# Attention and a routed expert layer: the routing of the last elements moved in among the expert tiles

## The chip, the cores and the metric

One core of one Trainium2 chip runs the kernel. The metric is the device time of one execution in microseconds (us).

## The reference, cut to what matters

```python
# x, ctx: 16 elements of 256 rows of 256 (float32); attention with 16 heads of 16
x = x + tanh(g_xattn) * attention(layernorm(x), ctx, ctx, Wq, bq, Wk, bk, Wv, bv)
xn = layernorm(x)
probs = softmax(xn @ router)                  # 8 experts
w, idx = top_k(probs, 2); w = softmax(w)      # two experts for each row
ffn = sum over the two: w * (silu(xn @ gate[e]) * (xn @ up[e])) @ down[e]
x = x + tanh(g_ffn) * ffn
```

The 4096 rows each go to two of eight experts.

## The kernel before, in words

The program has two stages. **Attention** runs in steps `Step(i, c)`, one for each of the 16 elements, with lead-in and lead-out steps. Within a step there are 16 places h, one for each head, and each engine's function `one` says what that engine does at each place. One step works on several elements at once: `step` is the element in its softmax and values, `post` (the one before) gets its gated heads, residual `x1` and second layer norm `xn`, `late` (two before) gets `xn` transposed and multiplied with the router (logits), and `route` (three before) gets its routing. Routing one element means: on DVE the top logit and its subtraction (h = 0, L955, L960), the choice of two experts (h = 2 to 9, L984 to L1006), two small weights steps (h = 12, 13), and the rows of the table (h = 15, L1029 to L1055); on ACT two exponentials (h = 1, L796, and h = 11, L816); on PE the ranks (h = 14, L1490 to L1494); on POOL four indirect DMAs that scatter the entries into the DRAM table `expert_rows` (L674). `base` counts the rows of each expert so far, so the elements are routed in order.

Elements are numbered 0 to 15 here (B = 16). `steps` runs the steps up to c = 16 (L340). So the routing of element 12 lies in step 15 and that of element 13 in step 16. Steps 17 and 18 are taken apart and placed behind expert tiles: element 14 is spread behind tiles 0 to 2, and element 15 behind tiles 2 to 5 (L855 to L862, L1290 to L1308, L1565 to L1571, and L698 to L701 for POOL).

**Experts** run in 71 tiles of 128 rows, eight to a turn, nine turns. For each tile, SP loads the 128 table entries (`info`, L526), POOL gathers the rows of `normed_rows` by them (`gather`, L597), PE transposes them into bank 0 (`rows_in_t`, L1324), ACT and DVE split them in a high and a low part (`rows_out`, L734 and L1261), PE makes gate and up with 12 matmuls (L1521), ACT the silu (L839), DVE the product (L1270), PE transposes it (L1540), ACT copies it (L846), PE multiplies with the down weights (L1531, one tile later), DVE weighs the result (L1277) and POOL adds it into the output (`scatter`, L687). On PE the order for tile n is gate and up of n, `rows_in_t(n + 1)`, down of n - 1, `hidden_t(n)`. On POOL it is `gather(n + AHEAD)`, `scatter(n)`. There are four `rows_in` buffers (NX = 4) and eight of `row_info`.

The first 16 tiles hold only rows of elements 0 to 11. Their plan (which expert, which table rows) is made on DVE by `early_plan` in step 15 at h = 7 (L1150), once element 11 has been counted. Then SP's `early_info` (L528) waits for the plan and for the table entries of elements 0 to 11, and loads the first AHEAD infos. POOL's `early_gathers` (L602) issues the first AHEAD gathers. In POOL's step 15 they stand behind the residual and the norm of element 14 (`add_x`, L637, and L619 to L628) and ahead of the four scatters of element 12. SP in step 15 then stores `x1` of element 14, loads the 4 MB of down weights (L507) in four DMAs and then the further infos up to number 7. The plan of the other 55 tiles (`late_counts`, `late_experts`, `late_plan`) is made behind tiles 5, 6 and 7. PE needs it from turn 2 on (L1578), SP from tile 16 on (L541).

The expert weights are split into a high part on ACT and a low part on DVE in 16 pieces, placed by hand (`HI_AT`, `LO_AT`). PE waits for all of them before tile 0 (L1574, L1575). ACT's `rows_out(0, 0)`, at h = 12 of step 16, also waits for `xn` of element 14, because `rows_hi` lies on memory that `x1` used; much of the expert stage's memory lies on buffers of attention in this way.

## Time and profile before

| | us |
|---|---|
| median of 3 runs (lowest to highest) | 829.43 (828.64 to 830.14) |
| the profiled execution | 836.34 |
| its span | 834.6 |

The rest of the profile is in the rows below. Times in it count from the start of the span. PE is TensorE matmul, PEld its weight load, DVE VectorE, ACT ScalarE, POOL GpSimd, SP SyncE. A line with an "x" count merges that many instructions. "Idle before" says how long the engine had been idle and what released it. PEclk is the granted TensorE clock as a share of 2.4 GHz.

### The profile page before, as it was taken

Reading aid. Unit: us, or ns where it says so; the run is one execution under the profiler, and the core shown is the slowest. Engines: PE = TensorE matmul, PEld = TensorE weight load, DVE = VectorE, ACT = ScalarE, POOL = GpSimd, SP = SyncE. Lnnn points to the kernel's source line nnn. Section 1 sums busy time; section 2 is a strip of 40 time slices with the busy share of each in tenths; the row PEclk is TensorE's granted clock in tenths of the full one; section 3 lists DMA queues with packets and bytes.
Section 4 is the critical chain, followed back from the end, with each engine's and each line's share of the span. In section 5 each row is a group of like instructions: output and inputs, shape, how many; then the busy total and the mean of one; then the engine's idle time right before and its main releaser. Section 6 shows DMA issues by size and latency. Waiting matters only on the chain.

```text
span 834.6 us, 17681 instructions
## 1 busy us (share of the span) xinstructions
PE 734.1 (88%) x4806; PEld 552.4 (66%) x4807; DVE 469.9 (56%) x1488; ACT 424.3 (51%) x758; POOL 380.0 (46%) x419
## 2 busy tenths in 40 slices
PE   3379999989898999988759779999999999999996
PEld 2256666556566666644347658888888887888884
DVE  4167889979797999988875442222223232222221
ACT  2228888958687888886835313232323222222221
POOL 4422333545354554434373544444444444444452
PEclk9689999999899999998859889999999999999999
DMA  4477888987778877773193333333333333333232
GB/s 133 134 185 209 233 240 237 140 200 153 174 185 178 175 178 193 188 188 101 39 255 50 29 36 52 51 51 51 50 50 50 50 48 50 48 52 48 45 58 32
DMA packets 84998, 96.41 MB, mean 116 GB/s; under 512 B 21104, under 2 KB 72304, under 8 KB 84944
## 3 DMA queue, kind: packets, MB, share of 16 engines
q1 hardware_dynamic: 68976, 77.06, 38.0%
q0 software_dynamic: 15680, 18.69, 15.0%
q8 instruction: 27, 0.44, 0.3%
q14 instruction: 27, 0.22, 0.2%
q10 hardware_dynamic: 288, 0.00, 0.0%
HBM read 64.83 MB, written 30.88 MB: 115 GB/s over the span
## 4 chain that ended last, share of the span: by engine, by line
PE 61%; issue 9%; ACT 8%; DMA 7%; DVE 6%; POOL 2%; SPq 1%; another core or an unknown queue 0%; POOLq 0%; ACTq 0%; DVEq 0%
PE bank L1521 22%; PE bank L1531 14%; ACT work L769 4%; PE bank L1335 4%; PE bank L1394 4%; PE bank L1342 4%; DMA work<-split_k 4%; PE bank L1540 3%; PE bank L1357 3%; PE bank L1371 3%; DMA rows_in<-normed_rows,row_info 2%; ACT work L791 2%; PE bank L1324 2%; DVE maxes L1071 1%; DMA out_rows<-y_sb,row_info 1%
## 5 line engine op out<-in xcount | busy, mean ns | idle before, releaser
L1071 DVE TENSOR_REDUCE maxes<-bank 128x2 f32<-128x512 f32 x256 | 172.7, 678 | 45.8 <-PE bank L1371 43.5
L687 POOL DMA_INDIRECT out_rows<-y_sb,row_info x71 | 112.5, 1584 | 179.4 <-DVE y_sb L1277 159.0
L791 ACT ACTIVATE work<-bank 128x512 f32<-128x512 f32 x256 | 152.8, 603 | 66.6 <-PE bank L1394 60.8
L1270 DVE TENSOR_TENSOR silu<-silu,bank 128x512 f32<-128x512 f32 x71 | 48.9, 688 | 183.6 <-PE bank L1521 178.4
L1531 PE MATMUL bank<-w_dn,hid_t 128*128 x568 | 137.8, 387 | 0.8 <-ACT hid_t L846 0.8
L1521 PE MATMUL bank<-hi,rows_hi 128*128 x284 | 118.0, 416 | 4.7 <-issue 4.6
L1371 PE MATMUL bank<-work 96*128 96x256 bf16 x512 | 101.2, 280 | 22.1 <-DMA work<-split_k 12.9
L1531 PEld LDWEIGHTS bank<-w_dn,hid_t 128*128 128x128 f32 x568 | 104.8, 195 | 12.7 <-issue 1.0
L1521 PE MATMUL bank<-hi,rows_lo 128*128 x284 | 112.0, 394 | 0.0
L1521 PE MATMUL bank<-w_lo,rows_hi 128*128 x284 | 111.7, 393 | 0.0
L1394 PE MATMUL bank<-work 112*128 112x256 bf16 x512 | 101.0, 280 | 9.4 <-ACT work L791 9.3
L846 ACT COPY hid_t<-bank 128x512 f32<-128x512 f32 x71 | 41.6, 586 | 130.4 <-PE bank L1540 130.4
L614 POOL TENSOR_TENSOR work<-work 128x512 bf16<-128x512 f32 x32 | 37.0, 1156 | 121.2 <-ACT work L754 117.4
L597 POOL DMA_INDIRECT rows_in<-normed_rows,row_info x71 | 71.6, 1009 | 21.6 <-issue 20.4
L1394 PEld LDWEIGHTS bank<-work 112*128 112x128 bf16 x512 | 42.8, 101 | 53.4 <-issue 18.7
L1335 PE MATMUL bank<-work 128*128 128x256 f32 x256 | 75.1, 426 | 1.6 <-ACT work L830 1.6
L1277 DVE TENSOR_SCALAR y_sb<-bank,row_info 128x256 f32<-128x256 f32 x71 | 34.4, 484 | 70.6 <-DMA out_rows<-y_sb,row_info 46.3
L1371 PEld LDWEIGHTS bank<-work 96*128 96x128 bf16 x512 | 46.3, 99 | 41.9 <-DVE maxes L1071 17.1
L839 ACT ACTIVATE silu<-bank 128x512 f32<-128x512 f32 x71 | 42.5, 598 | 61.9 <-PE bank L1521 61.0
L674 POOL DMA_INDIRECT expert_rows<-entry,slots x64 | 64.1, 1002 | 19.6 <-issue 19.2
L1357 PE MATMUL bank<-work 128*32 128x256 f32 x1024 | 72.4, 397 | 0.6 <-ACT work L791 0.6
L734 ACT CAST rows_hi<-bank 128x256 fp32r<-128x256 f32 x71 | 26.4, 372 | 81.5 <-PE bank L1324 81.5
(147 smaller groups left out, 1132.3 us busy)
## 6 DMA issues: line engine op xcount, KB each, us to landing
work<-in_x SPq DMA_DIRECT2D x32, 256.0 KB, 6.3
work<-in_ctx_t SPq DMA_DIRECT2D x32, 256.0 KB, 5.0
split_k<-work SPq DMA_DIRECT2D x16, 384.0 KB, 3.5
...
```

Of the source, the lines that this page charges most:

```text
L597: nc.gpsimd.indirect_dma_start(out=rows_in[k][:, :], out_offset=None, in_=rows_from(normed, number), in_offset=bass.IndirectOffsetOnAxis(a ...
L674: nc.gpsimd.indirect_dma_start(out=table[:, :], out_offset=bass.IndirectOffsetOnAxis(ap=slots[k][:, n:n + 1], axis=0), in_=entry[k][:, n, ...
L687: nc.gpsimd.indirect_dma_start(out=rows_from(out, number), out_offset=bass.IndirectOffsetOnAxis(ap=row_info[w][:, 0:1].bitcast(U32), axis= ...
L791: nc.scalar.activation(probs[h % NPROB], st_bank[h % 2][:, :], ACT.Exp, scale=float(HD) ** -0.5).then_inc(exp_done, 1)
L1071: nc.vector.tensor_reduce(maxes[:, v // 8, (v // 4) % 2, 2 * (v % 4):2 * (v % 4) + 2], s_bank[v % 2][:, :].rearrange("p (h s) -> p h s", h ...
L1270: nc.vector.tensor_tensor(silu[n % 2][:, :], silu[n % 2][:, :], gu_bank[n % 2][1][:, :], ALU.mult).then_inc(hid_ready, 1)
L1335: i = nc.tensor.matmul(to[:, c * S:(c + 1) * S], w_qk[t][:, dt, c, :], of[:, dt, :], start=dt == 0, stop=dt == DT - 1)
L1357: i = nc.tensor.matmul(pv_bank[STRIP * s:STRIP * (s + 1), (g % 2) * S:(g % 2 + 1) * S], v_aug[el.turn()][:, kt, h, :], probs[h % NPROB][:, ...
L1371: i = nc.tensor.matmul(s_bank[v % 2][:, (h - h0) * S:(h - h0 + 1) * S], q_st[k][0:KROWS, h, j * P:(j + 1) * P], k_st[k][0:KROWS, h, :], st ...
L1394: i = nc.tensor.matmul(st_bank[h % 2][:, kt * S:(kt + 1) * S], k_st[k][0:KROWS + MAXROWS, h, kt * P:(kt + 1) * P], q_st[k][0:KROWS + MAXRO ...
L1521: i = nc.tensor.matmul(gu_bank[n % 2][g][:, :], rows[n % 2][:, dt, :], w[:, bass.ds(expert * F, F)], start=dt == 0 and m == 0, stop=dt == ...
L1531: i = nc.tensor.matmul(bank[4][:, 0:D], hid_t[n % 2][:, ft, :], w_dn[:, ft, bass.ds(expert * D, D)], start=ft == 0, stop=ft == FT - 1)
```

## The change

The last steps are taken apart further. `one` gets an argument `kept`: "route" keeps only the routing part of a step, "rest" everything but it. `steps` ends at step 14, and steps 15 to 18 are written out by hand on each engine.

The routing of elements 12 to 15 is finished behind expert tiles 0, 3, 6 and 9 in turn (rows on DVE, then four scatters on POOL). Between those lie the parts of each element: for element 14 the transposes of `xn` behind tile 1, the logits behind tile 2, the first exponential behind tile 3; for element 15 behind tiles 4, 5 and 6. The choices of elements 13, 14 and 15 come behind tiles 1, 4 and 7, their second exponentials, weights and ranks behind tiles 2, 5 and 8. The late plan moves to tiles 9, 10 and 11. AHEAD goes from 3 to 4. POOL's `early_gathers` comes first in its step 15, and DVE's `early_plan` moves from h = 7 to h = 1. On DVE `rows_out(0, 0)` now comes before the heads and the residual of element 15. The transposes and logits of element 13 go to bank 3, those of elements 14 and 15 to bank 7 (`bank_c`). `y_sb` and `rows_lo` change their places in memory, and with that DVE's wait on `xn_out[0]` before tile 1's `weigh` is gone. Turn 1 is unrolled on ACT and DVE.

The hunks left out repeat the `kept` lines on ACT, DVE and PE, use `xn_bank` and `logits_at` where the banks were named before, and take out the old call of `early_gathers`.

```diff
--- before.py
+++ after.py
@@ -178,7 +178,7 @@
...
         NW = 8
-        AHEAD = 3
+        AHEAD = 4
         U = 8
@@ -259,11 +259,11 @@
...
         rows_hi = [sb(f"rows_hi{k}", [P, DT, P], F32R) for k in range(2)]
-        y_sb = [sb(f"y_sb{k}", [P, D]) for k in range(2)]
+        sb("first_normed", [P, QT, D])
         silu = [sb(f"silu{k}", [P, F]) for k in range(2)]
         hid_t = [sb(f"hid_t{k}", [P, FT, P]) for k in range(2)]
-        sb("first_residual", [P, QT, D])
         rows_lo = [sb(f"rows_lo{k}", [P, DT, P], F32R) for k in range(2)]
+        y_sb = [sb(f"y_sb{k}", [P, D]) for k in range(2)]
@@ -327,6 +327,7 @@
...
+        NOWHERE = Step(0, -9)
         FIRST, LAST = 5, B - 6
@@ -337,7 +338,7 @@
...
                     one(Step(i, FIRST + c))
-            for c in range(LAST + 1, B + 1):
+            for c in range(LAST + 1, B - 1):
                 one(Step(0, c))
@@ -372,6 +373,16 @@
...
             return isinstance(el.i, int) and el.c == B - 1
+
+        def xn_bank(el):
+
+            if isinstance(el.i, int) and el.c == B - 3:
+                return bank[3]
+            return bank_c if isinstance(el.i, int) and el.c >= B - 2 else bank_a
+
+        def logits_at(el):
+            first = 2 * QT * E if isinstance(el.i, int) and el.c >= B - 2 else 0
+            return xn_bank(el)[:, first:first + QT * E]
@@ -534,7 +545,8 @@
...
             steps(sp, one)
-            one(Step(0, B + 1))
+            for c in range(B - 1, B + 2):
+                one(Step(0, c))
@@ -606,8 +618,14 @@
...
-            def one(step):
+            def one(step, kept="all"):
                 lead, prep, post, route = step.to(4), step.to(3), step.to(-1), step.to(-3)
+                if kept == "route":
+                    step = lead = prep = post = NOWHERE
+                if kept == "rest":
+                    route = NOWHERE
+                if isinstance(step.i, int) and step.c == B - 1:
+                    early_gathers()
@@ -676,6 +692,8 @@
...
             steps(pool, one)
+            one(Step(0, B - 1), "rest")
+            one(Step(0, B), "rest")
@@ -695,10 +713,8 @@
...
                     scatter(n % 2, n % NW, U * i + n)
-                    if first and n == 2:
-                        one(Step(0, B + 1))
-                    if first and n == 5:
-                        one(Step(0, B + 2))
+                    if isinstance(i, int) and U * i + n in (0, 3, 6, 9):
+                        one(Step(0, B - 1 + (U * i + n) // 3), "route")
@@ -814,15 +834,11 @@
...
                         nc.scalar.activation(edge_e[:, :], edge[:, :], ACT.Exp).then_inc(route_exp, 1)
-                    if isinstance(step.i, int) and step.c == B and h == 12:
-                        act.wait_ge(x1_out[0], 16 * B // 2)
-                        act.wait_ge(xn_ready, QT * (B - 1))
-                        rows_out(0, 0)
                     if late.live() and h == 13:
...
                             act.wait_ge(logit_ps, late.count(1, 0))
-                        nc.scalar.copy(xn_t.rearrange("p t s -> p (t s)"), (bank_c if last_element(late) else bank_a)[:, :]).then_inc(xn_t_sb, 1)
+                        nc.scalar.copy(xn_t.rearrange("p t s -> p (t s)"), xn_bank(late)[:, :]).then_inc(xn_t_sb, 1)
                     if lead.live() and h == 14:
@@ -852,18 +868,24 @@
...
                     hidden_out(n, number)
-                    if isinstance(i, int) and i == 0 and n == 0:
-                        one(Step(0, B + 1), (13,))
-                    if isinstance(i, int) and i == 0 and n == 1:
-                        one(Step(0, B + 1), (11,))
-                    if isinstance(i, int) and i == 0 and n == 2:
-                        one(Step(0, B + 2), (1,))
-                    if isinstance(i, int) and i == 0 and n == 4:
-                        one(Step(0, B + 2), (11,))
-
-            one(Step(0, B + 1), (1,))
+                    if isinstance(number, int) and number in (1, 4):
+                        one(Step(0, B + number // 4), (13,), "rest")
+                    if isinstance(number, int) and number in (2, 5, 8):
+                        one(Step(0, B + number // 3), (11,), "route")
+                    if isinstance(number, int) and number in (3, 6):
+                        one(Step(0, B + number // 3), (1,), "route")
+
+            one(Step(0, B - 1), range(11))
+            one(Step(0, B - 1), range(11, H), "rest")
+            one(Step(0, B), (3, 4), "rest")
+            act.wait_ge(x1_out[0], 16 * B // 2)
+            act.wait_ge(xn_ready, QT * (B - 1))
+            rows_out(0, 0)
+            one(Step(0, B - 1), (11,), "route")
+            one(Step(0, B), (1,), "route")
             turn(0, False)
-            with act.Fori(1, TURNS - 1) as i:
+            turn(1, False)
+            with act.Fori(2, TURNS - 1) as i:
                 turn(i, False)
@@ -1023,8 +1044,8 @@
...
                         dve.wait_ge(rank_ps, route.count(1, 1))
-                        if last_element(route.to(1)):
-                            dve.wait_ge(logit_ps, B)
+                        if isinstance(route.i, int) and B - 3 <= route.c < B - 1:
+                            dve.wait_ge(logit_ps, route.c + 2)
                         ranks = bank_c[:, 0:QT * E].rearrange("p (j e) -> p j e", e=E)
@@ -1147,7 +1168,7 @@
...
                             route_rows(n)
-                    if isinstance(step.i, int) and step.c == B - 1 and h == 7:
+                    if isinstance(step.i, int) and step.c == B - 1 and h == 1:
                         early_plan()
@@ -1283,33 +1304,34 @@
...
                         rows_out(n + 1, number + 1)
-                    if first and n == 1:
-                        dve.wait_ge(xn_out[0], 16 * B // 2)
                     if not (first and n == 0):
                         weigh(n - 1, number - 1)
-                    if first and n == 0:
-                        one(Step(0, B + 1), range(2, 10))
-                    if first and n == 1:
-                        one(Step(0, B + 1), (12, 13))
-                    if first and n == 2:
-                        one(Step(0, B + 1), (15,))
-                        one(Step(0, B + 2), (0,))
-                    if first and n == 3:
-                        one(Step(0, B + 2), range(2, 10))
-                    if first and n == 4:
-                        one(Step(0, B + 2), (12, 13))
-                    if first and n == 5:
-                        one(Step(0, B + 2), (15,))
+                    if isinstance(number, int) and number in (0, 3, 6, 9):
+                        if number == 0:
+                            one(Step(0, B - 1), (12, 13), "route")
+                        one(Step(0, B - 1 + number // 3), (15,), "route")
+                        if 0 < number < 9:
+                            one(Step(0, B + number // 3), (0,), "route")
+                    if isinstance(number, int) and number in (1, 4, 7):
+                        one(Step(0, B + number // 3), range(2, 10), "route")
+                    if isinstance(number, int) and number in (2, 5, 8):
+                        one(Step(0, B + number // 3), (12, 13), "route")
+                    if isinstance(number, int) and number == 9:
                         late_counts()
-                    if first and n == 6:
+                    if isinstance(number, int) and number == 10:
                         late_experts()
-                    if first and n == 7:
+                    if isinstance(number, int) and number == 11:
                         late_plan()
+            one(Step(0, B - 1), range(12))
+            one(Step(0, B - 1), range(12, H), "rest")
+            one(Step(0, B), (8, 9), "rest")
             rows_out(0, 0)
-            one(Step(0, B + 1), (0,))
+            one(Step(0, B), (10, 11, 13, 14), "rest")
+            one(Step(0, B), (0,), "route")
             turn(0, True, False)
-            with dve.Fori(1, TURNS - 1) as i:
+            turn(1, False, False)
+            with dve.Fori(2, TURNS - 1) as i:
                 turn(i, False, False)
@@ -1441,6 +1467,8 @@
...
                             pe.wait_ge(rest_ready, prep.count(2 * CHUNK, 2 * CHUNK))
+                        elif last_element(post):
+                            pe.wait_ge(heads_gated, post.count(QT, 0))
                         elif route.live():
@@ -1452,8 +1480,6 @@
...
                         maxima_t(nxt, 0)
-                    if isinstance(step.i, int) and step.c == B and h == 10:
-                        rows_in_t(0, 0, 16)
                     if lead.live() and h == 13:
@@ -1469,13 +1495,15 @@
...
                         pe.wait_ge(xn_ready, late.count(QT, QT))
-                        if last_element(late):
-                            pe.wait_ge(rank_used, B - 2)
-                        else:
+                        if xn_bank(late) is bank_a:
                             pe.wait_ge(heads_gated, post.count(QT, 1))
+                        elif xn_bank(late) is bank_c:
+                            pe.wait_ge(rank_used, late.c - 1)
+                            if late.c == B - 1:
+                                pe.wait_ge(route_in, late.to(-1).count(2, 1))
                         for dt in range(DT):
                             for j in range(QT):
-                                i = nc.tensor.transpose((bank_c if last_element(late) else bank_a)[:, dt * S + j * P:dt * S + (j + 1) * P],
+                                i = nc.tensor.transpose(xn_bank(late)[:, dt * S + j * P:dt * S + (j + 1) * P],
                                                         xn[late.turn()][:, j, dt * P:(dt + 1) * P], ident[:, :])
@@ -1485,8 +1513,8 @@
...
                             pe.wait_ge(max_t_sb, step.count(4, 4))
-                        elif step.to(-4).live():
-                            pe.wait_ge(rank_used, step.to(-4).count(1, 1))
+                        elif route.to(-1).live():
+                            pe.wait_ge(rank_used, route.to(-1).count(1, 1))
                         nc.tensor.matmul(bank_c[:, 0:E], earlier[:, :], routed[:, 0, :], start=True, stop=True)
@@ -1553,7 +1581,6 @@
...
                         pe.wait_ge(heads_gated, QT * B)
-                        pe.wait_ge(route_in, 2 * (B - 2) + 1)
                     gate_up(n, number, expert)
@@ -1561,14 +1588,21 @@
...
                         down(n - 1, number - 1, before)
+                    if first and n == 0:
+                        pe.wait_ge(route_in, 2 * (B - 3) + 1)
                     hidden_t(n, number)
-                    if first and n == 0:
-                        one(Step(0, B + 1), (12,))
-                    if first and n == 1:
-                        one(Step(0, B + 1), (15,))
-                        one(Step(0, B + 1), (14,))
-                    if first and n == 4:
-                        one(Step(0, B + 2), (14,))
+                    if isinstance(number, int) and number in (1, 4):
+                        one(Step(0, B + number // 4), (12,), "rest")
+                    if isinstance(number, int) and number in (2, 5):
+                        one(Step(0, B + number // 3), (15,), "rest")
+                    if isinstance(number, int) and number in (2, 5, 8):
+                        one(Step(0, B + number // 3), (14,), "route")
+
+            one(Step(0, B - 1), range(14))
+            one(Step(0, B - 1), (14, 15), "rest")
+            one(Step(0, B), (2, 8), "rest")
+            rows_in_t(0, 0, 16)
+            one(Step(0, B - 1), (14,), "route")
```

## Rows read from the trace of the kernel before

**Rows 1.** Windows: us, busy of PE, PEld, DVE, ACT, POOL, PEclk, DMA share, GB/s.

```profile
434.20:505.20 71.00, 58.70 (x276) 47.51 (x276) 29.62 (x120) 25.15 (x41) 34.65 (x31) 0.88 0.38 42
505.20:834.60 329.40, 316.72 (x1594) 266.05 (x1592) 92.50 (x184) 95.14 (x183) 158.65 (x122) 0.99 0.33 49
```

**Rows 2.** Timeline of PE, 430 to 506: start, us, line, [idle before <-releaser].

```profile
434.21 0.78 PE L1521 MATMUL bank<-hi,rows_hi 128*128 x1
...
440.43 0.60 PE L1478 MATMUL bank<-ident,work 128*128 128x128 f32 x4
440.97 0.49 PE L1521 MATMUL bank<-hi,rows_hi 128*128 x1
...
447.15 0.48 PE L1521 MATMUL bank<-hi,rows_hi 128*128 x1
...
452.28 0.48 PE L1521 MATMUL bank<-hi,rows_hi 128*128 x1
...
458.22 0.49 PE L1521 MATMUL bank<-hi,rows_hi 128*128 x1 [0.21 <-issue]
...
463.58 0.48 PE L1521 MATMUL bank<-hi,rows_hi 128*128 x1
...
472.24 3.62 PE L1531 MATMUL bank<-w_dn,hid_t 128*128 x8
...
476.07 0.47 PE L1521 MATMUL bank<-hi,rows_hi 128*128 x1
...
500.03 0.48 PE L1521 MATMUL bank<-hi,rows_hi 128*128 x1
...
505.17 0.48 PE L1521 MATMUL bank<-hi,rows_hi 128*128 x1
```

**Rows 3.** Chain of waits, 375 to 505: start, us, what.

```profile
423.24 6.99 DMA rows_in<-normed_rows,row_info
...
465.81 5.90 DMA rows_in<-normed_rows,row_info
...
489.63 6.10 DMA rows_in<-normed_rows,row_info
...
500.28 2.76 PE bank L1521 x12
```

**Rows 4.** Timeline of POOL, 360 to 520.

```profile
405.06 1.54 POOL L674 DMA_INDIRECT expert_rows<-entry,slots  x1 [0.31 <-issue]
...
415.78 1.42 POOL L637 TENSOR_TENSOR work<-work 128x256 f32<-128x256 f32 x2 [7.92 <-DVE work L932]
...
421.04 2.02 POOL L628 TENSOR_SCALAR work<-work,rstd,shift 128x256 f32<-128x256 f32 x2 [0.30 <-POOL shift L621]
...
458.87 1.57 POOL L687 DMA_INDIRECT out_rows<-y_sb,row_info  x1 [2.53 <-DVE y_sb L1277]
...
501.29 1.58 POOL L687 DMA_INDIRECT out_rows<-y_sb,row_info  x1 [7.43 <-DVE y_sb L1277]
```

**Rows 5.** Timeline of SP's DMA queue, 400 to 500.

```profile
402.12 0.37 SPq L479 DMA_DIRECT2D normed_rows<-work  x1
413.01 2.62 SPq L526 DMA_DIRECT2D row_info<-expert_rows  x3
...
418.32 6.79 SPq L507 DMA_DIRECT2D w_dn<-in_w_down  x4
```

**Rows 6.** Waits of SP, 395 to 500: in total, times, longest.

```profile
SPq L531 <- DMA expert_rows<-entry,slots: 7.9, 1, 7.9
```

**Rows 7.** Timeline of DVE, 400 to 435.

```profile
404.53 1.22 DVE L379 TENSOR_TENSOR w_lo<-w_gu,hi 128x1024 fp32r<-128x1024 f32 x1
...
411.82 0.17 DVE L1214 CAST plan_row<-t_row 128x16 int32<-128x16 f32 x1
...
427.88 0.25 DVE L922 RECIPROCAL den<-bank 128x16 f32<-128x16 f32 x1
...
431.69 0.22 DVE L901 TENSOR_SCALAR mv<-mv 128x2 f32<-128x2 f32 x1
```

**Rows 8.** Timeline of ACT, 450 to 460.

```profile
453.17 1.28 ACT L796 ACT_TABLE_LOAD   x1
```

30 lines of the change are left out of this document (18 added, 12 removed).

## The prediction

> **What bounds the kernel now.** I read the windows first, to see which stage has room. From 505.20 to the end PE is busy 316.7 of 329.4 us at a granted clock of 0.99 [rows 1]: 61 tiles back to back, which nothing in this change shortens. In the 71.0 us before it, which hold tiles 0 to 9, PE is busy 58.7 us at 0.88. So I read the starts of the tiles in PE's timeline, by the first L1521 of each [rows 2]. A tile that waits for nothing takes 5.13 us (tile 2, 447.15 to 452.28), and ten take 51.3. Tile 0 starts at 434.21 and tile 10 at 505.17, which is 70.96 us. **19.7 us are lost over ten tiles.**
>
> The chain of waits says where. Three gathers stand in it: one ahead of tile 0 (issued at 423.24), one of 5.90 us at 465.81 and one of 6.10 us at 489.63 [rows 3]. The last two are the first gathers after four scatters of a routed element. The scatter of tile 2 starts at 458.87, the four table scatters follow, and the gather of tile 6 starts at 465.81, 6.94 us later [rows 3, 4]. It lands at 471.71. Tile 5 began at 463.58 and its twelve matmuls take about 2.8 us [rows 2, 3], so PE stood from 466.4 to 471.7. Then it ran at the lower clock of 1.2 GHz: the down matmuls took 3.62 us [rows 2]. From tile 5 to tile 6 it took 12.49 us, 7.4 more than 5.13. The clock is about 2 us of that.
>
> Ahead of tile 0, POOL had the infos' rows to hand but was at the norm of element 14 until 423.06 [rows 4]; only then came the gathers. DVE in that time did the choices of element 13, which stand ahead of the heads of element 15 at 427.88 [rows 7].
>
> **The change, part by part.**
>
> *Start of the early gathers.* The plan was ready at 411.99 [rows 7] and the first info left at 413.01 [rows 5], 1.0 us later. At h = 1 the same plan comes some 4 us earlier. Another wait then ends last: the one for the table entries of element 11. SP's store of L479 ends at 402.49, and SP then waited 7.9 us for those entries [rows 5, 6], to 410.4. With the same 1.0 us the first info leaves at 411.4, so the early plan gives 1.6 us, not 4. If the first info is taken to need 2 us (the gather that followed was held by POOL, so the trace gives no tighter value), POOL can gather from 413.4. A table scatter, the nearest like instruction, takes about 1.0 us and 0.3 of issue, and 1.54 at worst [rows 4]. Four gathers end at 418.6, at 420.8 by the worst. I take 418.6. Even at the 7.0 us of the slowest landing [rows 3] the rows of tile 0 are there at 420.4, before PE wants them.
>
> *What is queued behind them on POOL.* The residual of element 14 stood at 415.78 [rows 4] and now starts at about 418.8, 3.0 us later. DVE's second norm statistics wait for it, then POOL's norm, then ACT's `rows_out(0, 0)`. The norm took until 7.3 us after the residual's start [rows 4], so it ends at 426.1. ACT's cast and DVE's `rows_lo` follow in about 1 us. DVE's last weight pieces come out at the same point: what it still has after the statistics is four pieces of 1.2 us and little else, since the routing parts went behind tiles. **Tile 0 starts at 427.2 instead of 434.21: 7.0 us won**, between 8.5 (infos at once) and 4.8 (gathers at 1.54).
>
> The table scatter of 1.54 us began at 405.06, beside a `w_lo` piece of 1.22 us at 404.53 [rows 4, 7]. The Trainium skill, "SBUF — State Buffer", section "Who interferes with whom", says that a VectorE instruction with two SBUF inputs contends with a GpSimd one that reads SBUF, and the one that issues second is blocked. It speaks against the change, which puts four gathers among the pieces. By it up to 1.2 us for each of two gathers would be added and tile 0 would start some 2 us later; the one row agrees in sign and shows about half of that.
>
> *Moved behind tile 0 start.* DVE now does the heads, residual and statistics of element 15 after `rows_lo`. That took from 427.88 to 431.91 with three small weights instructions between [rows 7], so about 3.6 us here, and the top logit 0.4. ACT's first exponential of element 13 waits for that (431.2), then comes the table load for silu, 1.28 us [rows 8], and silu and the product of about 0.6 and 0.7. The product ends at about 434.0. Before, tile 0 took 440.97 - 434.21 = 6.76 us at the lower clock, with 0.54 of it the transposes of L1478 [rows 2], which now lie behind tile 1. I take 7.3 for tile 0, so **tile 1 starts at 434.5**: 0.5 us given back.
>
> The down weights follow the store of element 14's `x1`, so they too are 3.0 us later: 421.3 instead of 418.32 for the first issue. PE first needs them at the end of tile 1's gate and up, at 437.5. They are 4 MB; their issue alone took 6.79 us [rows 5]. I cost this at nothing, covered by tile 0; it would be 1 to 3 us if it were not.
>
> *PE work among the tiles.* Behind tiles 1 and 4 the transposes, 0.5 each. Behind tiles 2 and 5 logits and ranks: tile 1 took 6.18 us with them, so 1.05 each [rows 2]. Behind tiles 3 and 6 the exponential with its two table loads: tile 3 took 5.94, so 0.8 each [rows 2, 8]. Behind tiles 2 and 5 the second exponential is hidden by the logits (tile 2 of before took 5.13 with it). Behind tile 8 it has no cover: 0.8. Sum 5.5 us. DVE's late plan at tiles 9 to 11 is as long as it was at 5 to 7 and leaves five tiles before PE's turn 2: nothing.
>
> *The lead of four.* In steady state the scatter of tile n starts 1.26 us after tile n + 2 (501.29 against 500.03) [rows 2, 4]. With four table scatters behind it the next gather leaves 6.94 later and lands 5.9 to 6.1 after that [rows 3]: 14.2 us after tile n + 2 began. Before, that gather was for tile n + 4, wanted 5.13 + 2.8 = 7.9 after it. Now it is for tile n + 5, wanted at 10.26 + 2.8 = 13.1 plus what else lies on PE between. After tile 0 and tile 3 that is 1.05 + 0.8, and the scatter follows the tile start by 0.5 less, because of the transposes: margin 1.3. After tile 6 it is 0.8: 0.3 late. After tile 9 nothing: 1.1 late. I count 1.4 us of waiting. The bounds are nothing (if the landing is the shorter one) and 4 (two stalls with clock).
>
> **Sum.** Tile 10 starts at 434.5 + 9 x 5.13 + 5.5 + 0.3 = 486.5 instead of 505.17: 18.7 us. The stall after tile 9 takes 1.1 back: 17.6. I take 0.6 for a later rise of the clock in tile 0: **17 us**. The profiled execution spans 834.6 and took 836.34, 6.9 above the median; the span becomes 817.6 and the median of 829.43 becomes 812.4. Both stand for the same work, so I don't scale.
>
> **The rivals.**
>
> *A, smaller gain.* The two short waits are longer than 0.3 and 1.1, and each brings the lower clock for 2 us, as at 472.24 [rows 2]; or POOL's gathers meet the weight pieces and tile 0 starts 2 us later. Two stalls of 3.5 instead of 1.4 together, and 1.5 at the start: 17 - 5.6 - 1.5 gives about 10, so 819.5. For it: the margins are within 1 us of nothing. Against: the landing of 5.9 is the slowest kind shown outside the load of the down weights.
>
> *B, the start doesn't move.* The gathers wait longer for their infos, the residual and norm of element 14 end no earlier than 431, and tile 0 starts at 434 as before. The lead still removes two stalls of 7.4 and about 8: 829.4 - 15.4 + 3.0 (further PE work) + 1.4 = 818.4. Against it: the entries of element 11 had landed by 410.4.
>
> *C, slower.* Routes behind tiles are four now and were two. If the lead of four does not reach POOL's queue, because what decides is the queue of four scatters and not the buffers, each of the four costs what two cost before, about 7.7 us. Place: the gathers after the scatters of tiles 0, 3, 6 and 9. Price: 4 x 7.7 = 30.8 against 15.4, and 3.0 for the further work on PE, less the 7.0 of the start: 829.4 + 11.4 = 841. It decides once a gather behind table scatters needs over 11 us to land (5.13 more than now). Against it: the gather of tile n + 5 stands ahead of that scatter's successor, and its buffer is free long before.
>
> *D, the change doesn't do what it says.* The gathers could be bound to infos that come no earlier, at the start and later, since SP sends infos after the down weights; two stalls stay and only their place moves: 829. Against: an info for tile n + 8 needs only the scatter of tile n.
>
> **Chances.** Forecast 0.63, A 0.18, B 0.11, C 0.05, D 0.03. The range of 8 in 10 goes from 809 (start 1.5 better, no waits) to 820 (A and B). Within 0.2% is about what a measurement can tell, 1.7 us: 0.03. Faster 0.92, slower 0.05.
>
> **What would show it.** The first L597 near 413, with four in a row ahead of the residual L637, and that residual near 418.8: right on the start. L1521 of tile 0 near 427 and of tile 10 near 486.5. Gather waits of L1324 in the chain gone or under 1.5 us; five pairs of table loads among the tiles. It is wrong if PE waits over 3 us at L1324 in tiles 4, 7, 10 or 13, if the first down L1531 waits for `w_dn`, or if tile 0 starts after 430.

## The result, and the profile after

The changed kernel takes **821.6 us** (median of 9 runs, 817.86 to 827.12) against 829.43 (9 runs, 828.05 to 833.45) for the kernel before on the same chip: ratio 0.9891, interval 0.9863 to 0.992. It is 7.8 us faster, where 17 were forecast. The 821.6 lies above the range of 809 to 820.

The profiled execution spans 817.1 us and took 818.88, 17.5 less than the one of before (836.34). That is more than the medians differ, and 8.4 us of it lie ahead of everything that the change touches: the residual of element 13 starts at 394.80 in the trace of before and at 386.38 in this one. The attention steps take a different time from one execution to the next (in four executions on one chip, of e4 to e7 below, that residual starts between 389.72 and 395.31). So every figure below counts from that residual, called **the mark**. From the mark to the start of tile 16 it was 141.91 us, and now it is 133.63: 8.28 us won, which agrees with the medians. From the start of tile 16 to the start of tile 70 nothing changed (282.50 and 282.22).

Windows of the profile after, from tile 0 to 10, from tile 10 to 16, and the rest (columns as in [rows 1]):

```profile
420.00:480.20 60.20, 56.33 (x291) 46.19 (x291) 32.01 (x146) 31.01 (x49) 32.78 (x31) 0.97 0.43 83
480.20:520.00 39.80, 34.98 (x156) 28.27 (x156) 16.16 (x54) 9.50 (x19) 22.04 (x18) 0.91 0.44 50
520.00:817.10 297.10, 285.69 (x1436) 239.85 (x1436) 82.99 (x165) 85.45 (x165) 142.43 (x109) 0.99 0.31 49
```

Tiles 0 to 9 now take 60.2 us at a clock of 0.97; they took 71.0 at 0.88 [rows 1]. But the six tiles behind them take 39.7, where they took 31.5. PE's timeline after shows where (L1549 is the old L1521, L1346 the old L1324, L1559 the down matmuls, once L1531):

```profile
428.21 0.49 PE L1549 MATMUL bank<-hi,rows_hi 128*128 x1 [0.65 <-issue]
...
480.27 0.49 PE L1549 MATMUL bank<-hi,rows_hi 128*128 x1 [0.28 <-issue]
...
485.19 0.46 PE L1346 MATMUL bank<-ident,rows_in 128*128 128x128 f32 x2 [1.92 <-DMA rows_in<-normed_rows,row_info]
485.46 3.60 PE L1559 MATMUL bank<-w_dn,hid_t 128*128 x8
...
489.26 0.48 PE L1549 MATMUL bank<-hi,rows_hi 128*128 x1
...
499.56 0.48 PE L1549 MATMUL bank<-hi,rows_hi 128*128 x1
...
505.00 0.44 PE L1346 MATMUL bank<-ident,rows_in 128*128 128x128 f32 x2 [2.46 <-DMA rows_in<-normed_rows,row_info]
505.28 3.00 PE L1559 MATMUL bank<-w_dn,hid_t 128*128 x8
...
508.79 0.74 PE L1549 MATMUL bank<-hi,rows_hi 128*128 x1
```

Tile 10 takes 8.99 us (480.27 to 489.26) and tile 13 takes 9.23 (499.56 to 508.79), against 5.13 for a tile that waits for nothing. PE waits about 2 us for gathered rows each time, and then the down matmuls take 3.60 and 3.00 us instead of 1.89, at the lower clock of 1.2 GHz (the granted clock was 0.81 in tile 10, 0.85 in tile 13 and 1.00 in tile 11 between them). Two stalls, as before, but of 4 us each instead of 7 to 8, and later. What leads up to the second, in the chain of waits:

```profile
487.70 3.75 DMA out_rows<-y_sb,row_info
...
492.23 3.79 DMA out_rows<-y_sb,row_info
...
499.20 5.76 DMA rows_in<-normed_rows,row_info
```

In the kernel before, the same chain went from a gather back through POOL's own instructions to DVE, and the landing of an output scatter stood in it once (3.77 us, from 453.45, ahead of the first late gather). Now two **output scatters**, one right behind the other, stand ahead of the gather. POOL's timeline after, scatters of tiles 1 to 9 (L609 gather, L705 output scatter):

```profile
442.88 1.63 POOL L705 DMA_INDIRECT out_rows<-y_sb,row_info  x1 [0.30 <-issue]
...
449.68 1.59 POOL L705 DMA_INDIRECT out_rows<-y_sb,row_info  x1 [3.87 <-DMA out_rows<-y_sb,row_info]
...
454.30 1.59 POOL L705 DMA_INDIRECT out_rows<-y_sb,row_info  x1 [1.73 <-issue]
...
462.55 1.62 POOL L705 DMA_INDIRECT out_rows<-y_sb,row_info  x1 [0.30 <-issue]
...
467.56 1.59 POOL L705 DMA_INDIRECT out_rows<-y_sb,row_info  x1 [2.08 <-PE bank L1346]
...
472.20 1.60 POOL L705 DMA_INDIRECT out_rows<-y_sb,row_info  x1 [1.75 <-issue]
...
479.16 0.98 POOL L609 DMA_INDIRECT rows_in<-normed_rows,row_info  x1 [0.30 <-issue]
480.44 1.62 POOL L705 DMA_INDIRECT out_rows<-y_sb,row_info  x1 [0.31 <-issue]
...
487.70 1.60 POOL L705 DMA_INDIRECT out_rows<-y_sb,row_info  x1 [4.32 <-issue]
...
492.23 1.59 POOL L705 DMA_INDIRECT out_rows<-y_sb,row_info  x1 [1.63 <-DMA out_rows<-y_sb,row_info]
```

The scatter of tile 0 (434.56) starts 0.8 us after tile 2 (433.80), as forecast. The one of tile 1 comes behind four table scatters and a gather, at 442.88, and the one of tile 2 then waits until 449.68, because every output scatter first waits (in the code) until the one before it has landed: 6.8 us from one start to the next. Where nothing stands between, the spacing is 4.6 (449.68 to 454.30). A tile that waits for nothing takes 5.13, so there POOL catches up by only 0.5 us; it gains up to 2.0 where a tile is longer (tile 7, 6.62). Each group sets it back by 2 to 3: 8.25 us pass from the output scatter ahead of the four (454.30, tile 3) to the one behind them (462.55, tile 4). The next spacing is 6.80, 5.01, 7.26 and 6.05 us behind the four groups in turn, since the scatter behind a group lands after 6.0, 4.2, 6.5 and 5.3 us; most others land after 3.7 to 3.9. The scatter of tile 6 starts at 472.20, 3.1 us after tile 8 (469.10); the one of tile 9 at 492.23, 3.0 after tile 11 (489.26, and a stall lies between). The waits of POOL that the profile puts down to a landing, tile 10 to the end (in total, times, longest), first of after, then of before:

```profile
POOL out_rows L705 <- DMA out_rows<-y_sb,row_info: 22.6, 11, 2.9
```

```profile
POOL out_rows L687 <- DMA out_rows<-y_sb,row_info: 8.3, 4, 2.9
```

At the start of the tiles things went nearly as forecast. POOL after:

```profile
405.14 1.95 POOL L609 DMA_INDIRECT rows_in<-normed_rows,row_info  x1 [6.52 <-DMA row_info<-expert_rows]
...
410.87 1.41 POOL L655 TENSOR_TENSOR work<-work 128x256 f32<-128x256 f32 x2
414.71 1.63 POOL L637 TENSOR_TENSOR rstd<-mv,minus_half 128x2 f32<-128x2 f32 x1 [2.42 <-DVE mv L923]
```

and DVE after:

```profile
398.85 0.18 DVE L1235 CAST plan_row<-t_row 128x16 int32<-128x16 f32 x1
...
405.00 1.22 DVE L390 TENSOR_TENSOR w_lo<-w_gu,hi 128x1024 fp32r<-128x1024 f32 x1
...
414.54 3.49 DVE L390 TENSOR_TENSOR w_lo<-w_gu,hi 128x1024 fp32r<-128x1024 f32 x3
419.47 0.42 DVE L1282 TENSOR_TENSOR rows_lo<-bank,rows_hi 128x256 fp32r<-128x256 f32 x1 [1.45 <-ACT rows_hi L750]
```

The plan is ready at 398.85, four gathers run from 405.14, the residual of element 14 starts at 410.87 and tile 0 at 420.04: 33.66 us from the mark, 39.41 before.

### The profile page after: what moved, and what is told of

It reads as the page before. It is cut to its first block and busy times, and to the rows that moved or that the text cites. A ratio compares the mean times of both kernels' runs of the same rounds, so it can differ in the third digit from the quotient of the medians.

```text
span 817.1 us, 17656 instructions
## 1 busy us (share of the span) xinstructions
PE 732.7 (90%) x4806; PEld 549.9 (67%) x4807; DVE 469.8 (57%) x1488; ACT 429.2 (53%) x762; POOL 380.2 (47%) x419
## 5 line engine op out<-in xcount | busy, mean ns | idle before, releaser
L705 POOL DMA_INDIRECT out_rows<-y_sb,row_info x71 | 112.8, 1589 | 164.9 <-DVE y_sb L1298 103.1
L1559 PE MATMUL bank<-w_dn,hid_t 128*128 x568 | 137.2, 385 | 0.8 <-ACT hid_t L862 0.8
L1549 PE MATMUL bank<-hi,rows_hi 128*128 x284 | 118.2, 416 | 9.7 <-issue 5.3
L1559 PEld LDWEIGHTS bank<-w_dn,hid_t 128*128 128x128 f32 x568 | 103.9, 193 | 12.6 <-issue 1.0
L1549 PE MATMUL bank<-hi,rows_lo 128*128 x284 | 111.8, 394 | 0.0
L1549 PE MATMUL bank<-w_lo,rows_hi 128*128 x284 | 111.7, 393 | 0.0
L609 POOL DMA_INDIRECT rows_in<-normed_rows,row_info x71 | 71.8, 1011 | 30.4 <-issue 19.5
L1361 PE MATMUL bank<-work 128*128 128x256 f32 x256 | 72.9, 416 | 1.6 <-ACT work L846 1.6
L1549 PEld LDWEIGHTS bank<-hi,rows_hi 128*128 128x128 f32 x284 | 54.1, 190 | 21.2 <-issue 12.3
```

Of the source, the lines that this page charges most:

```text
L609: nc.gpsimd.indirect_dma_start(out=rows_in[k][:, :], out_offset=None, in_=rows_from(normed, number), in_offset=bass.IndirectOffsetOnAxis(a ...
L705: nc.gpsimd.indirect_dma_start(out=rows_from(out, number), out_offset=bass.IndirectOffsetOnAxis(ap=row_info[w][:, 0:1].bitcast(U32), axis= ...
L1361: i = nc.tensor.matmul(to[:, c * S:(c + 1) * S], w_qk[t][:, dt, c, :], of[:, dt, :], start=dt == 0, stop=dt == DT - 1)
L1549: i = nc.tensor.matmul(gu_bank[n % 2][g][:, :], rows[n % 2][:, dt, :], w[:, bass.ds(expert * F, F)], start=dt == 0 and m == 0, stop=dt == ...
L1559: i = nc.tensor.matmul(bank[4][:, 0:D], hid_t[n % 2][:, ft, :], w_dn[:, ft, bass.ds(expert * D, D)], start=ft == 0, stop=ft == FT - 1)
```

## The experiments

The question was what makes the gathers of tiles 11 and 14 late. **Theory M:** the output scatters run in a chain through their landings, and the four table scatters make one link longer, because they stand ahead in the same DMA queue; the lateness is carried to the next group. **Rival T:** it is POOL's own time for four more indirect DMAs. **Rival L:** the lead of four itself, or the buffers that it takes. A second question was which part made tile 0 start earlier.

The experiments ran on three chips on which the kernel before takes longer than above: a median of 844.02 (19 runs), 836.93 (one run) and 836.76 (7 runs). So the times are read beside those, and the stretches of each one's trace say where they come from. All stretches, in us; "before" and "after" are the two traces above:

```
run                         mark to T0  T0 to T10  T10 to T16   sum     chip's before
before                        39.41       70.96      31.54     141.91
after                         33.66       60.23      39.74     133.63
a0  after again               33.66       66.01      42.32     141.99     844.02
e1  table scatters spread     33.67       60.03      31.58     125.28     844.02
e2  gather ahead of them      33.76       62.43      45.89     142.08     844.02
e3  two chains                36.09       62.66      32.80     131.55     844.02
e4  lead of three             32.39       79.16      40.04     151.59     836.93
e5  gathers behind norm       37.01       60.02      41.65     138.68     836.93
e6  plan at h = 7             36.60       62.13      42.18     140.91     836.93
e7  POOL work, no queue       33.67       60.32      31.57     125.56     836.93
e8  the same, more of it      33.67       61.58      32.80     128.05     836.76
e9  e1, top logit first       33.65       58.34      31.59     123.58     836.76
e10 e9, two gathers first     31.79       58.43      31.57     121.79     836.76
e11 before, lead of four      38.90       61.79      31.59     132.28     836.76
```

From the mark to tile 0, the change, a0, e1, e2, e7, e8 and e9 agree within 0.11 us. Tile 1 varies: it takes 7.0 to 7.2 us in a0, e2, e3, e4, e6 and e8, at a granted clock of 0.76 to 0.78, and 5.6 at 1.00 in the others of the changed kernel. So 1.4 to 1.6 us of the column T0 to T10 of those six is the clock of tile 1 and no late gather.

**a0: the changed kernel again.** No edit.

> The changed kernel again, unchanged, as the one the others of this call are held against. I read each run by stretches of its own trace, because the attention stage ahead of the change differs from run to run: from the start of tile 0 to tile 10, and from tile 10 to tile 16 (39.7 us in the changed kernel, 31.5 before). Theory M (carried lateness): each output scatter waits until the one before it has landed, so POOL, once made late by four table scatters, regains only half a us a tile, and is still late when the next four come; the stalls at tiles 7, 10 and 13 come again, 1.5, 3.9 and 4.1 us. Theory Q (queue): the gather behind the table scatters lands 2 us later than another because the DMA queue is in order; same stalls.

It took 839.33, ratio 0.997 (0.9931 to 1.0008): on this chip the change brings nothing that is clear of noise. The trace has three stalls: tile 7 takes 10.3 us, tile 10 takes 6.9 and tile 13 takes 13.9, where 1.5, 3.9 and 4.1 us of delay were expected. POOL's timeline of this run shows the link behind the third group of table scatters, 9.3 us from one output scatter to the next, where the trace above has 7.3:

```profile
495.47 1.62 POOL L705 DMA_INDIRECT out_rows<-y_sb,row_info  x1 [0.30 <-issue]
...
504.76 1.60 POOL L705 DMA_INDIRECT out_rows<-y_sb,row_info  x1 [6.36 <-issue]
```

**e1: the table scatters spread over the tiles.** Two behind the scatter of the tile, one behind each of the next two.

```diff
-            def one(step, kept="all"):
+            def one(step, kept="all", some=range(K_TOP * QT)):
...
-                    for n in range(K_TOP * QT):
+                    for n in some:
...
+            SPREAD = {0: (0, (0, 1)), 1: (0, (2,)), 2: (0, (3,)), 3: (1, (0, 1)), 4: (1, (2,)), 5: (1, (3,)),
+                      6: (2, (0, 1)), 7: (2, (2,)), 8: (2, (3,)), 9: (3, (0, 1)), 10: (3, (2, 3))}
...
-                    if isinstance(i, int) and U * i + n in (0, 3, 6, 9):
-                        one(Step(0, B - 1 + (U * i + n) // 3), "route")
+                    number = U * i + n
+                    if isinstance(i, int) and number in SPREAD:
+                        el, some = SPREAD[number]
+                        one(Step(0, B - 1 + el), "route", some)
```

> Edit: the four table scatters of an element are spread over POOL's iterations (two, one, one; two and two for the last), nothing else. M: POOL is never over 2.6 us late, no gather is late: tile 10 to tile 16 takes 31.6 to 32 us instead of 39.7, tile 0 to 10 1.5 us less, in all 9 us less than the changed kernel, some 812 us by the median. Q: a gather behind one or two table scatters still lands late, but it is issued early enough; the same 9 us. A third theory, that the stalls come from something else in tiles 10 and 13 (the late plan on DVE, the table loads on ACT), expects no change.

827.02, ratio 0.9832 (0.9755 to 0.9909), and on the same chip 12.3 less than a0. All three stalls of a0 are gone: tiles 10 to 16 take 31.58, where a0 has 42.32 and the kernel before had 31.54. The same sixteen table scatters are issued, so their number is not the cause. The output scatters keep nearly the pace of the tiles. One of them (466.38) still lands after 8.1 us, and the next starts 8.9 after it; two tiles on POOL is on time again, 1.3 us after tile 8. POOL's timeline of e1, later:

```profile
490.46 1.62 POOL L705 DMA_INDIRECT out_rows<-y_sb,row_info  x1 [0.30 <-issue]
...
495.71 1.62 POOL L705 DMA_INDIRECT out_rows<-y_sb,row_info  x1 [1.05 <-DVE entry L1077]
```

**e2: the gather ahead of the table scatters, the output scatter behind them.**

```diff
+                    if isinstance(i, int) and U * i + n in (1, 4, 7, 10):
+                        one(Step(0, B - 1 + (U * i + n) // 3), "route")
                     scatter(n % 2, n % NW, U * i + n)
-                    if isinstance(i, int) and U * i + n in (0, 3, 6, 9):
-                        one(Step(0, B - 1 + (U * i + n) // 3), "route")
```

> Edit: the four table scatters stay together but come one gather later, between the next tile's gather and its output scatter. M: the output scatters are as late as now and stay late, but the gather that stalled PE is issued 5.1 us earlier; the next gathers have a tile more of slack, so no stall is left: as e1, 9 us less than the changed kernel, give or take 1. Q: the gather now stands ahead of the table scatters in the queue and lands in 3.8 us; also no stall. If the lateness carried by the chain is worse than I think, stalls of 1 to 3 us stay at tiles 11 and 14.

840.25, ratio 0.9949 (0.9907 to 0.999), as slow as a0, where 9 us less were expected. It freed one gather and cured nothing: the stalls moved to tiles 11 and 14, which take 12.0 us each. POOL's timeline of e2, an output scatter right behind four table scatters, the gather of tile 12 and the next output scatter:

```profile
496.59 1.61 POOL L705 DMA_INDIRECT out_rows<-y_sb,row_info  x1 [0.30 <-issue]
498.50 1.00 POOL L609 DMA_INDIRECT rows_in<-normed_rows,row_info  x1 [0.31 <-issue]
...
506.64 1.59 POOL L705 DMA_INDIRECT out_rows<-y_sb,row_info  x1 [7.14 <-issue]
```

In tile 11 PE waits for that gather until 506.12, so it took 7.6 us to land, though it now stands second behind the table scatters. It also left late: the scatter of tile 6 had started 6.7 us after tile 8, since the link behind the group before was 6.6 us long. The scatter of 496.59 lands after 9.3 us, the longest landing of all, and the next link is 10.05. That makes POOL later still, but the gather that stalls PE here was issued ahead of that wait.

**e3: two chains.** The output scatters of odd tiles go to another tensor in DRAM, and each kind waits for its own kind alone, on POOL and also where DVE and SP wait for landings. The kernel leaves the rows of odd tiles out of its output.

```diff
+        sink = nc.dram_tensor("sink_rows", [TOKENS + SPARE, D], F32, kind="Internal").ap()
...
-                    pool.wait_ge(y_out, 16 * number)
+                    pool.wait_ge(y_out[k], 16 * half)
...
-                    out=rows_from(out, number), out_offset=bass.IndirectOffsetOnAxis(ap=row_info[w][:, 0:1].bitcast(U32), axis=0),
-                    in_=y_sb[k][:, :], in_offset=None, compute_op=ALU.add).then_inc(y_out, 16)
+                    out=rows_from((out, sink)[k], number), out_offset=bass.IndirectOffsetOnAxis(ap=row_info[w][:, 0:1].bitcast(U32), axis=0),
+                    in_=y_sb[k][:, :], in_offset=None, compute_op=ALU.add).then_inc(y_out[k], 16)
```

> Edit: odd tiles add their rows into another DRAM tensor, with a semaphore of its own, so that an output scatter waits for the one two tiles before and not for the last one. It leaves the odd tiles' rows out of the output. M: after four table scatters POOL catches up by 1.9 us a tile instead of 0.5, so at tiles 7, 10 and 13 the gathers leave 1.5 to 2.4 us earlier and the three stalls shrink to at most the 0.3 and 1.1 us of the prediction: 7 to 9 us less than the changed kernel. Q: the landing of 5.8 us behind table scatters stays, and so do the stalls: within 2 us of the changed kernel.

824.64, ratio 0.9777 (0.9714 to 0.984). The table scatters stand in fours as in the change, and yet tile 10 takes 5.2 us, and tile 13 takes 6.5: 1.3 more than 5.13, where the prediction had 1.1 behind tile 9. Ahead of the third group POOL is on time (the scatter of tile 6 starts as tile 8 does), and the gather behind it still lands after 6.7 us, but in time. Behind the first group PE waits 1.05 us in tile 4, for a gather that took 7.6 us to land. So with the chain of landings away, the prediction's sum for the lead of four holds. (Tile 0 started 2.4 us later after the mark than in the change. The first info left 19.15 us after the mark instead of 15.95; why is open, and it lies ahead of the tiles compared.) POOL's timeline of e3 shows the scatter of tile 9 started by its data and not by a landing:

```profile
504.18 1.59 POOL L707 DMA_INDIRECT sink_rows<-y_sb,row_info  x1 [2.91 <-DVE y_sb L1300]
506.07 0.97 POOL L692 DMA_INDIRECT expert_rows<-entry,slots  x1 [0.30 <-issue]
```

**e7 and e8: POOL's time without the queue.** In place of the table scatters of the last three elements stand small operations of POOL, seven (e7) or ten (e8). The kernels leave the table entries of these elements out, so their rows are not computed; the first 16 tiles hold none of them.

```diff
+                    if isinstance(route.i, int) and route.c >= B - 3:
+                        for n in range(7):
+                            pool.wait_ge(held_step, 7 * (route.c - (B - 3)) + n)
+                            nc.gpsimd.tensor_scalar(held[:, :], held[:, :], 1.0, 0.0, ALU.mult, ALU.add).then_inc(held_step, 1)
+                        return
```

> Edit: for elements 13, 14 and 15 POOL does seven small operations (about 5 us) in place of the four table scatters; it leaves the table entries of these elements out, so their rows are not computed. POOL's time stays, the DMA queue's work goes. If the backlog of table scatters in the queue delays the gather (5.8 us instead of 3.8) and the next output scatter (6.4 us instead of 3.8), the stalls at tiles 10 and 13 fall to under 1 us each: tile 10 to tile 16 in 31.6 to 33 us. If POOL's own time and the chain of landings alone cause them, 38 us or more stay.

> Edit: as e7_time_no_queue, with ten small operations instead of seven. In e7 they kept POOL 1.5 us shorter than four table scatters do (5.4 us from the output scatter's start to the next gather instead of 6.95), so its result could come from that. Ten make it about 7 us. Theory M with the queue's backlog: still no stall at tile 10, under 1 us at tile 13, tile 10 to 16 in 31.6 to 33 us. If POOL's time was what e7 took away, the 39 to 42 us of the changed kernel come back.

e7 took 815.48 (one run, 21.5 below the one of before) and has no stall, but seven operations held POOL for only 5.4 us from the output scatter to the next gather, where the change has 6.96. So e8 was made; it took 829.73 (one run, 7.0 below the median of before on its chip). POOL's timeline of e8:

```profile
488.91 1.59 POOL L712 DMA_INDIRECT out_rows<-y_sb,row_info  x1 [1.75 <-issue]
489.95 5.39 POOL L694 TENSOR_SCALAR held<-held 128x256 f32<-128x256 f32 x10
495.74 1.02 POOL L611 DMA_INDIRECT rows_in<-normed_rows,row_info  x1 [0.40 <-issue]
497.06 1.61 POOL L712 DMA_INDIRECT out_rows<-y_sb,row_info  x1 [0.30 <-issue]
...
501.67 1.59 POOL L712 DMA_INDIRECT out_rows<-y_sb,row_info  x1 [1.69 <-issue]
```

Now it is 6.83 us (488.91 to 495.74), as good as the change. Tile 10 takes 5.2 and tile 13 takes 6.3; tiles 10 to 16 take 32.80, not 39.74. The scatter of tile 6 is as late as in the change (3.15 us after tile 8, at 485.76). So the lateness that meets the third group does not come from long landings behind the second: POOL's own time and the spacing of 4.6 make it. But the link behind the third group is 4.6 us (497.06 to 501.67) and not 7.3, and the gather lands before it is missed. Rival T alone accounts for the 1.2 at tile 13; the rest, some 7 us against the trace of the change, needs the longer landings of the DMA queue on top of that lateness.

**e4: a lead of three in the changed kernel. e11: a lead of four in the kernel before.**

```diff
-        AHEAD = 4
+        AHEAD = 3
```

> Edit: AHEAD back to 3 in the changed kernel. Each gather behind four table scatters is then wanted a tile earlier, so by theory M every one of the four routes gives a stall of about 5 us plus 2 us of lower clock: tile 0 to tile 16 takes some 20 us more than in the changed kernel (100 to 108 us there). If the lead were of no use, nothing changes.

```diff
-        AHEAD = 3
+        AHEAD = 4
```

> Edit: the kernel before with AHEAD = 4 and nothing else. The gathers behind its two routes are then wanted a tile later. By the arithmetic that held without the chain of landings, the first (tile 7's rows) is at most 1 us late instead of 5.2; the second comes three tiles after the first and meets POOL still late, so a stall of 2 to 4 us and the clock stay. Tile 0 to tile 10 takes 60 to 64 us instead of 71.0, and tile 0 starts 1.3 us later from the residual of element 13 (39.4 us). If the changed kernel's gain needs its other moves, this gives under 4 us.

e4: 842.83, one run, 5.9 above the one run of before on its chip. All four groups of table scatters now stall PE: tiles 3, 6, 9 and 12 take 11.3, 9.9, 12.5 and 13.2 us. From tile 0 to tile 16 it takes 119.2 us, 19 more than the change (20 were expected, though the 100 to 108 given with it were wrong). e11: 827.35, one run, 9.4 below. The first stall of before is gone (5.7 us instead of 12.5) and the second stays, 11.5 at tile 9: 6.3 us more than 5.13, where 2 to 4 were expected. From the mark to tile 16 it takes 132.28 us, which is 1.35 less than the whole change. **In this one run, on another chip, the one constant brings as much as the change.** What the rest wins at the start, it gives back through two more groups among the tiles. Rival L is out: the lead is what helps. In the chain of waits of e11 the stall that is left is a gather again:

```profile
485.57 6.76 DMA rows_in<-normed_rows,row_info
```

**e5: the early gathers behind the norm of element 14. e6: the early plan at h = 7.**

```diff
-                if isinstance(step.i, int) and step.c == B - 1:
-                    early_gathers()
...
                     norm_apply(post, rstd2, shift2, x1[post.turn()], xn[post.turn()], rstd2_step, xn_ready)
+                if isinstance(step.i, int) and step.c == B - 1:
+                    early_gathers()
```

> Edit: the first four gathers behind the residual and norm of element 14 again; the rest of the change stays. My step says that the gathers ahead of the norm delay the residual by 3 us and bring the rows early: without them the norm ends 3 us earlier, but the rows of tile 0 land some 9 us after it, so tile 0 starts 3 to 6 us later counted from the residual of element 13 (33.7 us in the changed kernel). The rival: the down weights' load and the norm were what mattered, and tile 0 starts as early or 1 to 2 us earlier.

```diff
-                    if isinstance(step.i, int) and step.c == B - 1 and h == 1:
+                    if isinstance(step.i, int) and step.c == B - 1 and h == 7:
                         early_plan()
```

> Edit: the early plan at h = 7 again. My step: the first info then waits for the plan and not for the table entries of element 11, 1.6 us later (0.9 by what the changed kernel's trace shows), and all behind it on POOL; tile 0 starts 1 to 1.6 us later counted from the residual of element 13. The rival, that the plan at h = 1 holds up DVE's work for step 15, says no change or earlier.

One run each: 831.86 and 835.29, 5.1 and 1.6 below the one run of before. e5: tile 0 starts 3.35 us later after the mark than in the change. e6: 2.94 later. In e6 the first gather starts 21.11 us after its mark (395.31 to 416.42), in the change 18.76. But the one in the change is a long one: it ends 20.71 after the mark, in e6 22.10. So the early plan is worth 1.39 there (1.6 were forecast). The other 1.55 come from the fourth gather, which waits for its own info. POOL's timeline of e6:

```profile
416.42 0.99 POOL L609 DMA_INDIRECT rows_in<-normed_rows,row_info  x1 [8.08 <-DMA row_info<-expert_rows]
...
421.76 0.94 POOL L609 DMA_INDIRECT rows_in<-normed_rows,row_info  x1 [1.85 <-DMA row_info<-expert_rows]
```

**e9: e1, and DVE's top logit of element 13 ahead of the rows of tile 0.**

```diff
+            one(Step(0, B), (0,), "route")
             rows_out(0, 0)
             one(Step(0, B), (10, 11, 13, 14), "rest")
-            one(Step(0, B), (0,), "route")
```

> Edit, on top of e1_spread: DVE takes the top logit of element 13 before its rows_out of tile 0 and before the heads and statistics of element 15, not after them. In tile 0 ACT's silu waits for the exponential of element 13, which waits for DVE: I sized this at 0.5 us and the tile takes 8.2 us instead of 6.76. If that chain is the cause, tile 0 takes 6.3 to 7 us and the whole 1.3 us less than e1 against the kernel before (1.8% faster instead of 1.7). If the lower clock or the down weights hold tile 0, it stays at 8.1.

822.41, ratio 0.9816 (0.9761 to 0.9872). Tile 0 takes 6.4 us instead of the 8.1 of e1. ACT's timeline of e9, where the exponential (L820) and the table load for silu now run while PE is at the gate and up of tile 0:

```profile
434.40 0.21 ACT L820 ACTIVATE ex<-lg 128x16 f32<-128x16 f32 x1
434.63 1.28 ACT L859 ACT_TABLE_LOAD   x1
437.96 0.60 ACT L859 ACTIVATE silu<-bank 128x512 f32<-128x512 f32 x1 [2.05 <-PE bank L1553]
```

In the changed kernel the first two of these rows read:

```profile
423.95 0.21 ACT L816 ACTIVATE ex<-lg 128x16 f32<-128x16 f32 x1 [4.41 <-DVE lg L981]
424.18 1.28 ACT L855 ACT_TABLE_LOAD   x1
```

**e10: e9, and only two gathers ahead of the residual of element 14**, the other two behind its norm.

```diff
-                for n in range(AHEAD):
+                for n in range(2):
                     gather(n % NX, n % NW, n, 16, None)
...
+            def more_early_gathers():
+                for n in range(2, AHEAD):
+                    gather(n % NX, n % NW, n, 16, None)
...
             one(Step(0, B - 1), "rest")
+            more_early_gathers()
             one(Step(0, B), "rest")
```

> Edit, on top of e9: only the gathers of tiles 0 and 1 stand ahead of the residual and norm of element 14, those of tiles 2 and 3 behind it. If each gather ahead of the residual delays tile 0 by its 1.27 us (as the run with three of them shows: 32.4 instead of 33.7 us from the residual of element 13 to tile 0), it now takes 31.1 us, and the whole is 3.8 us less than e1: 2.1% faster than before. If the rows of tiles 2 and 3 then come late behind the down weights, 2 us or more are lost at tiles 1 and 2.

819.16, ratio 0.9757 (0.969 to 0.9824). By its stretches, 121.79 us from the mark to tile 16, it is **the best version of all.** Tile 0 starts 1.86 us earlier after the mark than in e9, where 2.5 were expected: the residual of element 14 starts 2.49 earlier, but its norm ends 8.75 us after it and not 8.12. POOL's timeline of e10:

```profile
419.99 1.42 POOL L659 TENSOR_TENSOR work<-work 128x256 f32<-128x256 f32 x2
...
428.91 1.05 POOL L609 DMA_INDIRECT rows_in<-normed_rows,row_info  x1 [0.17 <-POOL work L650]
```

## Why the prediction was off

Each step, as time after the mark (394.80 in the trace that it was made from):

```
step                                predicted      measured
start of the first gather             18.6           18.76
residual of element 14                24.0           24.49
end of its norm on POOL               31.3           32.61
start of tile 0                       32.4           33.66
start of tile 1                       39.7           41.83
start of tile 10                      91.7           93.89
tiles 10 to 16                        32.6           39.74
```

Together tile 16 came 9.3 us later after the mark than forecast: 7.1 of it lies in tiles 10 to 16, 1.3 ahead of tile 0 and 0.9 in tile 0.

**The step that failed is "The lead of four".** It took from steady state that the scatter of tile n starts 1.26 us after tile n + 2, and found 0.3 and 1.1 us of lateness, 1.4 in all and 4 at most. Two things that it used were right: the gather leaves 6.96 us after the scatter (6.94 predicted), and it lands 6.0 and 5.8 later (5.9 to 6.1 predicted). The 1.26 was wrong. Behind a group of table scatters POOL is late: 8.2 us pass from one output scatter to the next, then each waits for the landing of the one before, and at 0.5 us for a plain tile this is not made good until the next group, three tiles on. The longer landing behind a group makes the next spacing 2.2, 0.4, 2.7 and 1.4 us longer in turn than the plain 4.6. The scatter of tile 6 started 3.1 us after tile 8, not 1.26. Working with 3.1: 3.1 + 6.96 + 6.0 = 16.1 after tile 8, and the rows are wanted at 5.37 + 5.80 (tiles 8 and 9) + 2.8 = 13.97. That is 2.1 late, where PE's row shows 1.92, and the lower clock adds its 1.6 to 1.9. Two such stalls are 8.2 us, 7.1 more than the step had for tiles 10 to 16. The waits of 1.92 and 2.46 lie between the 1.5 us that the forecast allowed and the 3 that it named as a sign of being wrong. Even behind tile 3, where the step had a margin of 1.3, the rows of tile 8 came 0.68 late (PE, 466.14); that cost nothing, since the silu came as late, but in a0 PE waits 2.69 us there and tile 7 takes 10.3. In the kernel before, a group was always followed by a stall of PE of 7 to 8 us, in which POOL caught up, so its rows showed a punctual scatter ahead of each group (that of tile 2 came 0.65 us after tile 4, [rows 2, 4], that of tile 5 1.16 after tile 7). e3 takes the chain away and finds the prediction's number; e8 takes the group's work in the queue away and finds nearly the same time, though POOL stays late; e1 takes neither away but keeps them apart, and tiles 10 to 16 take what they took before.

**The start of the tiles** was right in its mechanism and 1.26 us too early. That the first gather started almost when said is luck: the first info left 15.95 us after the mark (16.6 predicted), and the gather followed 2.8 later (2.0). POOL's norm of element 14 ended 8.12 us after the residual began, not 7.3, and the residual itself began 0.5 late. The rows for it: the first gather took 1.95 us beside a `w_lo` piece of DVE that began at 405.00, the others 0.95; the first operation of the norm (L637) took 1.63 us beside the pieces from 414.54, and 0.69 to 0.73 elsewhere. Together 1.9 us. The Trainium skill, "SBUF — State Buffer", section "Who interferes with whom", says that a VectorE instruction with two SBUF inputs contends with a GpSimd one that reads SBUF. By that rule, the prediction had said, tile 0 would start some 2 us later; the trace agrees in sign, and tile 0 came 1.26 us later than forecast, 0.5 by the gather and 0.8 by the norm. The other runs bear it out for the gather: in a0, e1, e7, e8, e9 and e10 it starts anywhere from 19.24 to 19.72 us after the mark and takes 1.47 to 0.99, but like the one of the change (18.76 and 1.95) it always ends at 20.69 to 20.72, 0.9 us after the piece (which ends at 19.84). No run took the pieces away, so the cause is argued from the overlap. The two parts are worth 3.35 (gathers ahead, e5) and 2.94 (early plan, e6, said to be 1.6; 1.39 of it by the first gather and 1.55 by the fourth). With one gather fewer ahead of the residual, in e4, tile 0 came 1.27 us earlier; with two fewer, in e10, 1.86.

**Tile 0** was mis-sized: 8.2 us, not 7.3. The wait was named (ACT's first exponential waits for DVE), and ACT's row shows 4.41 us of it. From tile 0's start the product was to end 6.8 later; it ended 6.8 later (426.80 from 420.04). What was sized too small is what follows it: the transposes of the hidden tile, 0.63, start 0.14 after the product, and 0.65 of issue comes behind them. e9 shows that 1.7 us of tile 0 go away by the order of DVE's work alone, and tile 0 starts no later for it (33.65).

**PE work among the tiles** was right in sum: tile 1 to tile 10 took 52.06 us where 52.0 were predicted. That is in part luck, since its parts err both ways. The exponentials behind tiles 3 and 6, with their table loads, were put at 0.8 each; they fall in tiles 4 and 7, a tile later than the step on the lead counted them, where 0.5 and 1.5 are left beside the transposes. The one behind tile 8 falls in tile 9 and cost 0.7. Tile 7 takes 6.6 in e1 as well, with no late gather; there the hidden tile's transposes start 0.15 us after the down matmuls, and then come 0.85 us of issue ahead of tile 8. Tile 8 is the first of a turn, and ahead of tile 16, the next first one, there is issue of 0.4 to 0.5 too; why is open. The down weights were hidden, as said.

**The rivals.** A (819.5, given 0.18) is what happened: both short waits were longer than said, with the lower clock behind each, and the start came later. It priced the two stalls at 3.5 each, 7.0 together, where they cost 8.2, and the start at 1.5, where it was 1.26. It did not say why the waits would be longer. B is out, tile 0 started 5.75 earlier after the mark. C's mechanism, that the queue of four scatters decides and not the buffers, is partly true. Its point was a gather that needs over 11 us to land; none took more than 7.4 in the change or in a0. In its place the chain of output scatters takes back what the lead gave, 8.2 us of it here, and in a0 tiles 0 to 16 take 108.3 us, where the kernel before took 102.5 on the other chip. D is out by e4 and e11. The range ended at 820 because A and B, which it was built from at that end, came to 819.5 and 818.4; A's two stalls were 1.2 us too small, and tile 0 cost 0.9 us that neither had.

Open are: why a landing behind table scatters takes longer in one execution than in another (behind the third group 6.5 us in the change, 8.5 in a0 on another chip, 6.3 in e3 on that same chip), why behind the second group it takes less than behind the others, and how much of it is the queue's order and how much the transfer itself.
